# A gated delta rule in blocks of 32 tokens, its state held in 32x32 tiles, instead of blocks of 16 with a 128-wide state

## The chip, the core and the metric

The kernel runs on one NeuronCore of a Trainium2 chip. The metric is the time of one execution of the whole program on the device, in microseconds (us); the median of three runs of the kernel before is 3111.73 us (3104.69 to 3112.43).

## What is computed

The program is a stack of two small transformer layers on `x` of shape (2, 2048, 256): a delta-rule attention, a mixture of 8 experts, a softmax attention with 16 heads, and a gated feed-forward. Each adds to the residual. The change touches the first of them. Per batch row and head (16 heads, head width d = 16) it is a recurrence over 2048 tokens:

```
x_act = tanh(layernorm(x));  static = x_act @ W.T;  k = q = heads(x_act);  v = heads(static)
lam = sigmoid(lam_logit);    beta = eta * (1 - lam) / d
S = lam * S;  u = beta * (v_t - S^T k_t);  S = S + k_t u^T;  o_t = S^T q_t       # S is 16x16 per head
y = static + o;              x = x + layernorm(y) * gamma + beta_ln
```

## The kernel before, in words

The program is a row of phases, each a block of five instruction streams (SP issues DMAs, PE is TensorE, DVE VectorE, ACT ScalarE, POOL GpSimd) that ends before the next begins.

**Phase a** (`phase_a`, L74) works through 4096 tokens in 8 groups of 512. DVE makes the moments, ACT the tanh (L228), PE the transposes (L278), DVE copies them out (L178), PE makes `static` (L285) and, per head, the products of keys of neighbouring tokens (L296, the Gram products). L296 works in 32x32 tiles: each group issues 128 matmuls with 32x32 weights, one of every four in each quarter of the partitions. DVE scales them (L189), POOL adds two halves (L215); keys and values go to scratch `kv`, the products to `nn`.

**Phase t** (`phase_t`, L304) inverts, for each head and each block of 16 tokens, the unit triangular matrix made of those products, by forward substitution on DVE, in two halves of the sequence (`hf`), 15 steps of two instructions each (L350, L351). The result goes to scratch `tt` (L323). PE does nothing here.

**Phase d** (`phase_d`, L364) runs the recurrence. The sequence is 16 tiles of 128 tokens (`i`), each of 8 blocks of 16 (`n`), and both batch rows go side by side; so there are 128 steps, each of which needs the state that the step before left. One step on PE is `values` (L657, 8 matmuls: state times keys), in the first four steps of a tile `solve` for the next tile (L638, 8 matmuls), `fade_state` (L666, 4 matmuls, the decay of the state by an identity scaled with lam^16, 128x128) and `state` (L679, 8 matmuls, the update). Between them ACT copies the block's `u` from PSUM, scaled (L610), and DVE and ACT copy the state out of PSUM, two heads' diagonal 16x16 blocks each (L566, L613). The state `S` is 128 wide, with only its diagonal blocks filled. POOL multiplies the loaded keys by powers of lam (L469). When a tile is done, its raw `u` goes out to scratch `uu` and back in another layout (L428, L435), and POOL, DVE and ACT make `y`, its layer norm and the residual, and the moments for the next phase; the square roots are Newton steps on POOL (L476 to L481).

All matmuls of phase d are f32. The program emits each f32 matmul as two weight loads and two matmul instructions, so 8 matmuls stand in the trace as 16 records of MATMUL and 16 of LDWEIGHTS.

**Phases m, e, f** are the experts, the softmax attention and the last feed-forward. The change leaves them as they are, but for the square root of one layer norm that phase m now starts with. Each phase's instruction streams are written out in full (no loop) up to phase m; the later ones have loops.

The matmul that the change multiplies in number, in its form before (L657):

```
last = t_.matmul(psU[i % 2][group(b, qh), w, q2*4*d:(q2+1)*4*d], xt[p][:, i % 2, b, q, w], S[:, b, q], ...)
```

Of the kernel before, what the change touches and what calls it, by code (L numbers as in the profile page):

```python
# [73 lines left out]
def phase_a(nc, T, x_in, wT_in, eta_in, logit_in, kv, nn):  # L74

    X, ident, lam_c, nbeta, decay, push, ksq = T["X"], T["ident"], T["lam_c"], T["nbeta"], T["decay"], T["push"], T["ksq"]
    with ExitStack() as c:
# [4 lines left out]
        s_in = sb("s_in", [P, 2]); s_t = sb("s_t", [P, 3])  # L82
        pw = sb("pw", [P, C]); pwK = sb("pwK", [P, C]); cN = sb("cN", [P, C, C])
        mine = sb("mine", [P, 2, C]); odd = sb("odd", [P, 2]); pick = sb("pick", [P, C, C]); near = sb("near", [P, 2, C])
        st = sb("st", [P, GT, 6]); mv = sb("mv", [P, GT, 2])
# [3 lines left out]
        vs = sb("vs", [P, 2, GT, H, 2 * d]); sq = sb("sq", [P, GT * H, d])  # L89
# [3 lines left out]
        w_loaded = sem("w_loaded"); scal_loaded = sem("scal_loaded"); expz = sem("expz"); powers = sem("powers")  # L93
# [3 lines left out]
        v_done = sem("v_done"); v_kept = sem("v_kept"); k_kept = sem("k_kept")  # L97
        g_done = sem("g_done"); g_kept = sem("g_kept"); n_ready = sem("n_ready")
        v_stored = [sem(f"v_stored{i}") for i in range(2)]; n_stored = [sem(f"n_stored{i}") for i in range(2)]
# [3 lines left out]
        def _(sp):  # L103
            xt = x_in.rearrange("(n p) c -> p n c", p=P)
            sp.dma_start(s_in[:, 0:1], logit_in.to_broadcast([P, 1])).then_inc(scal_loaded, 16)
            sp.dma_start(s_in[:, 1:2], eta_in.to_broadcast([P, 1])).then_inc(scal_loaded, 16)
# [3 lines left out]
            sp.dma_start(wT[:], wT_in.rearrange("(k p) n -> p k n", p=P)).then_inc(w_loaded, 16)  # L110
# [3 lines left out]
            for g in range(NG):  # L114
                rows = slice(g * GTOK, (g + 1) * GTOK)
                sp.wait_ge(v_kept, g + 1)
                sp.wait_ge(k_kept, g + 1)
                sp.dma_start(kv[rows].rearrange("(j p) n -> p j n", p=P), vs[:, g % 2].rearrange("p j h n -> p j (h n)")).then_inc(v_stored[g % 2], 16)
                sp.wait_ge(n_ready, 4 * (g + 1))
                sp.dma_start(nn[rows].rearrange("(j p) n -> p j n", p=P),  # L120
                             na[:, g % 2].rearrange("p (j k) r o s -> p j (k r o s)", k=KC)).then_inc(n_stored[g % 2], 16)
            for par in range(2):
                sp.wait_ge(v_stored[par], NG // 2 * 16)
                sp.wait_ge(n_stored[par], NG // 2 * 16)

        @block.vector
        def _(dve):
# [3 lines left out]
            def constants():  # L131

                dve.wait_ge(expz, 1)
                ch.link(v.tensor_scalar(s_t[:, 1:2], s_t[:, 0:1], 1.0, None, ALU.add))
                ch.link(v.reciprocal(pw[:, 0:1], s_t[:, 1:2]))
                ch.link(v.tensor_scalar(s_t[:, 2:3], pw[:, 0:1], -1.0, 1.0, ALU.mult, ALU.add))
                ch.link(v.scalar_tensor_tensor(pwK[:, C - 1:C], s_t[:, 2:3], 1.0 / d, s_in[:, 1:2], ALU.mult, ALU.mult))
                v.memset(cN[:], 0.0)
                for n in range(1, C):
                    v.tensor_tensor(pw[:, n:n + 1], pw[:, n - 1:n], pw[:, 0:1], ALU.mult)  # L140
                    ch.link(v.tensor_tensor(pwK[:, C - 1 - n:C - n], pwK[:, C - n:C - n + 1], pw[:, 0:1], ALU.mult))
                v.tensor_scalar(nbeta[:], pwK[:, C - 1:C], -1.0, None, ALU.mult)
                v.tensor_copy(lam_c[:], pw[:, C - 1:C])
                for i in range(1, C):
                    v.tensor_copy(cN[:, i, 0:i], pwK[:, C - 1 - i:C - 1])
                dve.wait_ge(w_loaded, 32)
                of_chunk = ident[:].rearrange("p (c o t) -> p o t c", o=2, t=C)
                for o in range(2):
                    last = v.tensor_reduce(mine[:, o], of_chunk[:, o], AX.X, ALU.add)
                ch.link(last)  # L150
                last = v.tensor_reduce(odd[:], mine[:], AX.X, ALU.add)
# [3 lines left out]
                ch.link(v.tensor_tensor(pick[:, 0:2], mine[:], pwK[:].unsqueeze(1).to_broadcast([P, 2, C]), ALU.mult))  # L155
                v.tensor_reduce(push[:], pick[:, 0:2], AX.X, ALU.add, negate=True)
                ch.link(v.tensor_tensor(pick[:, 2:4], mine[:], pw[:].unsqueeze(1).to_broadcast([P, 2, C]), ALU.mult))
                v.tensor_reduce(decay[:], pick[:, 2:4], AX.XY, ALU.add).then_inc(powers, 1)
# [45 lines left out]
        def _(pool):  # L204
            g_ = nc.gpsimd
            for g in range(NG):
# [4 lines left out]
                g_.tensor_copy(vs[:, g % 2, :, :, 0:d].rearrange("p j h e -> p (j h) e"),  # L211
                               xa[:, g % 2].rearrange("p j (h e) -> p (j h) e", e=d)).then_inc(k_kept, 1)
# [5 lines left out]
        def _(act):  # L218
            a = nc.scalar

            def keys(g):
                act.wait_ge(stats, g + 1)
                if g >= 2:
                    act.wait_ge(k_kept, g - 1)
                    act.wait_ge(turned, g - 1)
# [28 lines left out]

            act.wait_ge(scal_loaded, 32)
# [1412 lines left out]
```

## Time and profile before

| | us |
|---|---|
| median of 3 runs | 3111.73 |
| the profiled execution | 3112.34 |
| its span (54761 instructions) | 3110.6 |
| PE busy | 2604.7 (84%) |
| DVE busy | 2040.7 (66%) |
| ACT busy | 1483.1 (48%) |
| POOL busy | 352.5 (11%) |

The page cuts the span in 40 slices; phases a, t and d are about the first ten of them. PE, PEld (weight loads), DVE, ACT and POOL are tenths of a slice in which the engine is busy, and PEclk the granted TensorE clock. The two slices without PE are phase t:

```profile
PE 5503777776599999499999999999999999996887
PEld 4403666665365555123323333232332323322666
DVE  6492222323355554499989899898998989972554
PEclk9656878888799999579999999999999999998999
```

A row of the timeline is start, length, engine, line, operation, tiles, partitions x elements and a count of merged instructions; in brackets stands the idle time before it with what ended it. "issue" there is idle time in which the engine waited for nothing that the profile shows.

### The profile page before, as it was taken

The numbers are of one execution on the slowest core, as the hardware profiler recorded it, in microseconds if no ns is written. First come the engines' busy times: TensorE is split into PE (matmuls) and PEld (weight loads), VectorE is DVE, ScalarE is ACT, GpSimd is POOL, SyncE is SP. The second block draws the span as 40 slices with busy tenths as digits, with TensorE's granted clock in tenths as the row PEclk, the third lists the DMA queues.
The fourth block names the chain that finished last, engine by engine and source line by source line (L and its number), as shares of the span: only waits on it lengthen the run. The fifth ranks groups of instructions, "written<-read, shape, count | busy, mean of one in ns | idle before, by whom it ended". The sixth has DMA issues, their size and how long they took to land. (4 is left out here: it accounts for less than half of the span.)

```text
span 3110.6 us, 54761 instructions
## 1 busy us (share of the span) xinstructions
PE 2604.7 (84%) x19232; PEld 1260.3 (41%) x19232; DVE 2040.7 (66%) x3952; ACT 1483.1 (48%) x1989; POOL 352.5 (11%) x866
## 2 busy tenths in 40 slices
PE   5503777776599999499999999999999999996887
PEld 4403666665365555123323333232332323322666
DVE  6492222323355554499989899898998989972554
ACT  3201323333133332136666666666666666675433
POOL 1300233333111122100000000000000000002000
PEclk9656878888799999579999999999999999998999
DMA  3413212121101121211100101001001001000000
GB/s 128 136 41 82 66 49 68 54 69 33 46 28 41 34 68 53 72 45 28 27 17 28 27 17 28 24 20 29 25 18 29 22 21 28 25 8 6 14 21 21
DMA packets 116946, 124.16 MB, mean 40 GB/s; under 512 B 28753, under 2 KB 96594, under 8 KB 116050
## 3 DMA queue, kind: packets, MB, share of 16 engines
q1 hardware_dynamic: 116690, 120.66, 13.6%
q8 instruction: 172, 2.82, 0.4%
q14 instruction: 84, 0.69, 0.1%
HBM read 74.04 MB, written 46.14 MB: 39 GB/s over the span
## 5 line engine op out<-in xcount | busy, mean ns | idle before, releaser
L1196 DVE TENSOR_REDUCE e_mx<-e_psM 128x1 f32<-128x512 f32 x2048 | 1315.8, 687 | 134.9 <-PE e_psM L1308 128.3
L1283 ACT ACTIVATE e_Pt<-e_psS 128x1024 f32<-128x1024 f32 x1024 | 992.7, 1021 | 530.1 <-PE e_psS L1317 526.8
L1308 PE MATMUL e_psM<-e_XS,e_QS 96*128 96x512 bf16 x2048 | 725.2, 394 | 34.8 <-DMA e_XS<-xp 24.2
L1317 PE MATMUL e_psS<-e_QS,e_XS 128*128 128x512 bf16 x2048 | 612.4, 381 | 16.0 <-issue 14.4
L1328 PE MATMUL e_psO<-e_Pt,e_Vh 128*32 128x512 f32 x4096 | 548.6, 608 | 0.7 <-ACT e_Pt L1283 0.7
L1308 PEld LDWEIGHTS e_psM<-e_XS,e_QS 96*128 96x128 bf16 x2048 | 198.0, 97 | 675.5 <-DVE e_mx L1196 473.2
L1317 PEld LDWEIGHTS e_psS<-e_QS,e_XS 128*128 128x128 bf16 x2048 | 197.8, 99 | 218.0 <-ACT e_Pt L1283 28.3
L566 DVE COPY d_S<-d_psS 16x128 f32<-16x128 f32 x256 | 71.9, 281 | 323.9 <-PE d_psS L679 321.6
L613 ACT ACTIVATE d_S<-d_psS 16x128 f32<-16x128 f32 x256 | 68.7, 268 | 258.7 <-PE d_psS L679 257.3
L666 PE MATMUL d_psS<-d_S,d_fade 128*128 128x128 f32 x1024 | 180.0, 329 | 0.0
L657 PE MATMUL d_psU<-d_S,d_xt 128*32 128x64 f32 x2048 | 66.8, 246 | 125.7 <-DVE d_S L566 125.4
L1258 POOL TENSOR_TENSOR e_M<-e_mneg,e_one 128x16 bf16<-128x16 f32 x32 | 7.1, 221 | 1452.8 <-DVE e_mneg L1201 1452.8
L959 ACT ACTIVATE m_sg<-m_psG 128x512 f32<-128x512 f32 x64 | 38.2, 597 | 279.8 <-PE m_psG L1015 279.8
L638 PE MATMUL d_psX<-tbd,d_kn 128*32 128x128 f32 x1024 | 53.0, 323 | 141.7 <-DMA tbd<-tt 141.7
L1328 PEld LDWEIGHTS e_psO<-e_Pt,e_Vh 128*32 128x32 f32 x4096 | 80.8, 108 | 215.8 <-issue 214.3
L666 PEld LDWEIGHTS d_psS<-d_S,d_fade 128*128 128x128 f32 x1024 | 152.1, 228 | 22.7 <-issue 17.8
L833 DVE SCALAR_TENSOR_TENSOR X<-m_psY,m_wt,X 128x256 f32<-128x256 f32 x256 | 106.2, 478 | 54.1 <-PE m_psY L1023 54.1
L822 DVE TENSOR_TENSOR m_hh<-m_psU,m_sg 128x512 f32<-128x512 f32 x64 | 44.3, 692 | 148.0 <-PE m_psU L1015 147.9
L1015 PE MATMUL m_psG<-m_xnT,m_wg 128*128 128x512 f32 x256 | 123.5, 605 | 0.3 <-issue 0.3
L1023 PE MATMUL m_psY<-m_wd,m_hh 128*128 128x256 f32 x512 | 121.0, 379 | 1.1 <-DVE X L833 1.1
L1015 PE MATMUL m_psU<-m_xnT,m_wu 128*128 128x512 f32 x256 | 121.5, 597 | 0.0
L1023 PEld LDWEIGHTS m_psY<-m_wd,m_hh 128*128 128x128 f32 x512 | 97.2, 190 | 41.5 <-issue 31.6
(212 smaller groups left out, 2396.6 us busy)
## 6 DMA issues: line engine op xcount, KB each, us to landing
e_QS<-qp SPq DMA_DIRECT2D x192, 64.0 KB, 2.5
e_XS<-xp SPq DMA_DIRECT2D x192, 64.0 KB, 2.5
kv<-a_vs SPq DMA_DIRECT2D x8, 1024.0 KB, 5.0
d_kn<-kv SPq DMA_DIRECT2D x32, 256.0 KB, 2.9
d_kg<-kv SPq DMA_DIRECT2D x64, 128.0 KB, 2.6
vx<-m_vst SPq DMA_DIRECT2D x8, 1024.0 KB, 6.7
e_Vh<-vx SPq DMA_DIRECT2D x32, 256.0 KB, 2.7
xp<-m_part SPq DMA_DIRECT2D x24, 256.0 KB, 2.5
```

The lines of the kernel that those rows point to most:

```text
L566: last = v.tensor_copy(*own_block(h))
L613: last = a.activation(*own_block(h), ACT.Copy)
L657: last = t_.matmul(psU[i % 2][group(b, qh), w, q2 * 4 * d:(q2 + 1) * 4 * d], xt[p][:, i % 2, b, q, w], S[:, b, q], start=(n == 0 and q2 == ...
L666: t_.matmul(psS[:, b, q, 0:4 * d], fade[:], S[:, b, q], start=True, stop=False, skip_group_check=True)
L833: v.scalar_tensor_tensor(xs, psY[:, j], wt[g % 2][:, j, e:e + 1], xs, ALU.mult, ALU.add).then_inc(y_used, 1)
L1015: last = t.matmul(o[k % 2][:], w[:, kc, e], xnT[g % 2][:, kc], start=(kc == 0), stop=(kc == KC - 1))
L1023: last = t.matmul(psY[:, j], hh[:, k % 2, j * P:(j + 1) * P], wd[:, k % NE], start=True, stop=True)
L1196: v.reduce_max(mx[r % 2][:, t, q:q + 1], psM[place(t * NQC + q) % MB][:], AX.X).then_inc(max_used, 1)
L1283: a.activation(Pt[kt % 2][:, half * 2 * QC:(half + 1) * 2 * QC], psS[half][:].rearrange("p a c -> p (a c)"), ACT.Exp, scale=float(d) ** -0 ...
L1308: t_.matmul(psM[at % MB][:], QS[r % RING][0:KR, t * P:(t + 1) * P], XS[r % RING][0:KR, q * QC:(q + 1) * QC], start=True, stop=True).then_i ...
L1317: last = t_.matmul(psS[half][:, q], XS[r % RING][:, kt * P:(kt + 1) * P], QS[r % RING][:, q0:q0 + QC], start=True, stop=True)
L1328: last = t_.matmul(psO[32 * j:32 * j + 32], Vh[r % 2][:, kt], Pt[kt % 2][:, j * QC:(j + 1) * QC], start=(kt == 0), stop=(kt == KT - 1))
```

## The change

It works in blocks of 32 tokens, so phase d has 64 steps; what it does in each part:

* **Phase a** also keeps the plain products of the second 16 tokens of a block with the first 16, scaled, in SBUF (`nO`, by ACT, `earlier`), and POOL writes the keys already multiplied by powers of lam (`kv`) and once more, with other powers, to a new scratch `kp`; POOL also adds the layer norm's bias to X here. The constants are made by doubling instead of one power at a time.
* **Phase t** inverts 16x16 blocks as before, then makes the off-diagonal 16x16 part of each 32x32 inverse as a product of three matrices on PE: 8 groups, each with 256 matmuls for `psA` and 256 for `psB`, all with 32 x 32 weights and 16 columns. Between the two, and after them, ACT copies PSUM out. ACT also transposes the solved blocks (`turn`), and there are two more trips through scratch (`t1`, `tn`).
* **Phase d** holds the state as one 32 x 16 tile per head, (`S` is 128 x 2 x 4 x 16), and every matmul is in 32x32 tiles: per step 32 for `solve`, 32 for `values`, 16 for `fade_state`, 32 for `state`. DVE copies out the state of batch row 0, ACT that of row 1.
* **The tail of phase d** drops one Newton run per tile; phase m makes all of these square roots at once on DVE at its start.

The core of the diff, phase t's new PE stream:

```
+            for m in range(NM):                       # NM = 8
+                s = m % 2
+                pe.wait_ge(l_loaded[s], 16 * (m // 2 + 1))
...
+                for h in range(H):
+                    for k in range(4):
+                        for r in range(4):
+                            cc = (r + k) % 4
...
+                            ins = t_.matmul(psA[32 * cc:32 * cc + 32, r, h * C:h * C + C], nO[rows, at:at + 2 * C], later[s][rows, cc, h * C:h * C + C], start=True, stop=True)
...
+                pe.wait_ge(f_loaded[s], 64 * (m // 2 + 1))
+                pe.wait_ge(a_kept, m + 1)
...
+                for h in range(H):
+                    for k in range(4):
+                        for cc in range(4):
...
+                            ins = t_.matmul(psB[32 * r:32 * r + 32, cc, h * C:h * C + C], first[s][rows, at:at + 2 * C], A[s][rows, r, h * C:h * C + C], start=True, stop=True)
```

the order of DMAs around it, on SP:

```
+            for hf in range(2):
+                solved(hf)            # waits t_ready; stores tt, then waits x_ready; stores t1 and tn's diagonal
+                load_group(4 * hf)
+                load_group(4 * hf + 1)
+                for k in range(4):
+                    m = 4 * hf + k
+                    store_low(m)
+                    if k + 2 < 4:
+                        load_group(m + 2)
```

ACT there does `turn(0)`, `keep(0)` to `keep(3)`, `turn(1)`, `keep(4)` to `keep(7)`. And phase d's steps:

```
-            for i in range(NI):
-                for n in range(NS):
-                    for b in range(B):
-                        values(i, n, b)
-                    if n < 4 and i + 1 < NI:
-                        for q in range(2 * (n % 2), 2 * (n % 2) + 2):
-                            solve(i + 1, n // 2, q)
-                    for b in range(B):
-                        fade_state(b)
-                    for b in range(B):
-                        state(i, n, b)
+            def values(n):
+                i, w = n // NS, n % NS
+                if w == 0:
+                    pe.wait_ge(x_kept, NS * (i + 1))
+                pe.wait_ge(s_kept, n + 1)
+                if n >= 1:
+                    pe.wait_ge(s_kept2, n)
+                for q in range(2):
+                    for k in range(4):
+                        for h in range(4):
...
+                            ins = t_.matmul(psUX[32 * g:32 * g + 32, h, at:at + d], xt[rows, i % 2, g // 2, 2 * (g % 2) + q, w], S[rows, g // 2, 2 * (g % 2) + q], start=True, stop=True)
...
+            for p in range(NS + 1):
+                solve(p)
+            for n in range(NN):                       # NN = 64
+                values(n)
+                if n < NN - 1:
+                    fade_state(n)
+                    state(n)
+                if n + NS + 1 < NN:
+                    solve(n + NS + 1)
```

the copies of the state:

```
-                    for h in range(2):
-                        last = v.tensor_copy(*own_block(h))
-                    last.then_inc(s_kept, 1)
+                    if n < NN - 1:
+                        dve.wait_ge(s_done, 4 * (n + 1))
+                        v.tensor_copy(S[:, 0].rearrange("p (f q) e -> p f (q e)", f=2), psS[:, 0:2, 0:2 * d]).then_inc(s_kept, 1)
```

## Rows read from the trace of the kernel before

**Rows 1.** Stretches: length, busy us (instructions) by engine, granted clock, DMA share, GB/s.
```profile
139.00:259.00 120.00, 0.00 (x0) 0.00 (x0) 99.29 (x62) 0.00 (x0) 8.50 (x33) 0.50 0.33 72
...
269.00:769.00 500.00, 367.48 (x6144) 309.51 (x6144) 143.54 (x503) 164.05 (x491) 156.31 (x465) 0.82 0.21 58
769.00:796.00 27.00, 0.00 (x0) 0.00 (x0) 6.70 (x26) 3.01 (x7) 14.89 (x46) 0.58 0.07 20
```

**Rows 2.** Timeline of phase d: one step of 16 tokens at full clock.
```profile
299.88 0.45 PE L657 MATMUL d_psU<-d_S,d_xt 128*32 128x64 f32 x16 [0.78 <-DVE d_S L566]
...
300.25 1.16 PE L666 MATMUL d_psS<-d_S,d_fade 128*128 128x128 f32 x8
300.40 0.37 ACT L610 ACTIVATE d_us<-d_psU,push 128x128 f32<-128x128 f32 x1 [0.26 <-PE d_psU L657]
...
301.34 0.69 PE L679 MATMUL d_psS<-d_us,d_kg 32*128 32x64 f32 x16
...
302.12 0.57 DVE L566 COPY d_S<-d_psS 16x128 f32<-16x128 f32 x2 [2.36 <-PE d_psS L679]
...
302.81 0.39 PE L657 MATMUL d_psU<-d_S,d_xt 128*32 128x64 f32 x13 [0.78 <-DVE d_S L566]
```

**Rows 3.** Timeline of PE in phase a: the Gram products of four groups.
```profile
33.20 2.15 PE L296 MATMUL a_psG<-a_xaM,a_xaT 32*32 32x64 f32 x199
37.36 0.79 PE L296 MATMUL a_psG<-a_xaM,a_xaT 32*32 32x64 f32 x57 [2.01 <-issue]
...
61.44 1.69 PE L296 MATMUL a_psG<-a_xaM,a_xaT 32*32 32x64 f32 x148
63.75 1.31 PE L296 MATMUL a_psG<-a_xaM,a_xaT 32*32 32x64 f32 x108 [0.62 <-issue]
...
74.07 2.67 PE L296 MATMUL a_psG<-a_xaM,a_xaT 32*32 32x64 f32 x250
79.10 0.31 PE L296 MATMUL a_psG<-a_xaM,a_xaT 32*32 32x64 f32 x6 [2.36 <-issue]
...
116.52 1.95 PE L296 MATMUL a_psG<-a_xaM,a_xaT 32*32 32x64 f32 x174
120.19 1.05 PE L296 MATMUL a_psG<-a_xaM,a_xaT 32*32 32x64 f32 x82 [1.73 <-issue]
```

**Rows 4.** Stretches of the first burst: columns as in rows 1.
```profile
33.20:35.35 2.15, 2.15 (x200) 1.95 (x199) 0.00 (x0) 1.97 (x2) 0.00 (x0) 1.00 0.05 19
35.35:37.36 2.01, 0.01 (x1) 0.00 (x0) 0.00 (x0) 0.00 (x0) 0.00 (x0) 1.00 1.00 374
```

**Rows 5.** DMA queues from 33.2 to 37.4 us.
```profile
q8 instruction: 1, 0.02, 1.3%
```

**Rows 6.** Page: engines (busy, share, instructions) and instruction queues (packets, MB, share).
```profile
PE 2604.7 (84%) x19232; PEld 1260.3 (41%) x19232; DVE 2040.7 (66%) x3952; ACT 1483.1 (48%) x1989; POOL 352.5 (11%) x866
...
q8 instruction: 172, 2.82, 0.4%
q14 instruction: 84, 0.69, 0.1%
```

**Rows 7.** Timeline: end of phase t, start and end of phase d.
```profile
200.49 48.18 SPq L323 DMA_DIRECT2D tt<-t_Tm  x4
...
259.31 0.82 SPq L411 DMA_DIRECT2D d_kn<-kv  x2
...
790.34 0.75 DVE L532 BATCH_NORM_STATS2 d_st<-X 128x6 f32<-128x256 f32 x2 [7.48 <-POOL X L497]
...
795.95 0.33 SPq L752 DMA_DIRECT2D m_gbias<-in_bias  x1
```

**Rows 8.** Groups by line: a copy of 128x1024 from PSUM by ACT.
```profile
L252 ACT ACTIVATE a_vs<-a_psV 128x1024 f32<-128x1024 f32 x8 | 8.2, 1023 | 14.3 <-PE a_psV L285 14.3
```

**Rows 9.** DMA issues: count, KB each, median us from issue to landing.
```profile
d_kn<-kv SPq DMA_DIRECT2D x32, 256.0 KB, 2.9
...
tt<-t_Tm SPq DMA_DIRECT2D x4, 1024.0 KB, 8.9
```

**Rows 10.** Timeline of PE in phase d: the same matmul at half and full clock.
```profile
268.99 3.64 PE L638 MATMUL d_psX<-tbd,d_kn 128*32 128x128 f32 x64 [135.34 <-DMA tbd<-tt]
...
290.45 0.63 PE L638 MATMUL d_psX<-tbd,d_kn 128*32 128x128 f32 x15
```

More of the change, by code:

```diff
@@ L265, in _ @@
                     square(g + 1)
+                earlier(g)
         @block.tensor
@@ L330, in _ @@
             g_.memset(Tm[:].rearrange("p f t h i -> p (f t h i)"), 0.0).then_inc(pchain, 1)
+            for i in range(2):
+                last = g_.memset(first[i][:, 4 * D:], 0.0)
+            last.then_inc(padded, 1)
             pool.wait_ge(pchain, 1)
             for hf in range(2):
+                if hf == 1:
+                    pool.wait_ge(z_stored, 16)
                 for t in range(C):
@@ L553, in of_output @@
                     dve.wait_ge(stats1, i)
-                moments(i, 0, Y[:, i % 2])
+                for b in range(B):
+                    last = v.bn_stats(st[0][:, b], Y[:, i % 2, b])
+                ch.link(last)
+                for b in range(B):
+                    last = v.bn_aggr(mv[:, b], st[0][:, b])
+                ch.link(last)
+                ch.link(v.tensor_scalar(ve[:], mv[:, :, 1], EPS, None, ALU.add))
+                v.tensor_scalar(mneg[:], mv[:, :, 0], -1.0, None, ALU.mult)
@@ L626, in _ @@
             t_ = nc.tensor
-            def solve(i, b, q):
-                if q == 0:
-                    if b == 0:
-                        pe.wait_ge(t_loaded[i % 2], 16 * CT * B * (i // 2 + 1))
-                    pe.wait_ge(kd_ready, B * i + b + 1)
-                    if i >= 1:
-                        pe.wait_ge(x_kept[b], 2 * i)
-                for h in range(4):
-                    hh = 4 * q + h
-                    last = t_.matmul(psX[b][32 * h:32 * h + 32, q], kn[:, i % RN, b, hh],
-                                     tbd[:, i % 2, b, :, hh * C:(hh + 1) * C], start=True, stop=True)
-                if q == QD - 1:
-                    last.then_inc(x_done[b], 1)
@@ L662, in fade_state @@
-            def fade_state(b):
-                for qh in range(2):
-                    q = slice(2 * qh, 2 * qh + 2)
-                    t_.matmul(psS[:, b, q, 0:4 * d], fade[:], S[:, b, q], start=True, stop=False, skip_group_check=True)
-            def state(i, n, b):
-                w = n // 2
-                if n == 0 and b == 0:
-                    pe.wait_ge(kg_loaded[i % 2], 16 * 4 * (i // 2 + 1))
-                if b == 0:
-                    pe.wait_ge(u_kept, NS * i + n + 1)
-                for q2 in range(2):
-                    for qh in range(2):
-                        q = 2 * qh + q2
-                        g = group(b, qh)
-                        last = t_.matmul(psS[:, b, q, 0:4 * d], kg[g, i % 2, w, q2 * P:(q2 + 1) * P], us[g, n % 2, q2 * 4 * d:(q2 + 1) * 4 * d], start=False, stop=True, skip_group_check=True)
-                if b == B - 1:
-                    last.then_inc(s_done, 1)
@@ new lines, in fade_state, with state @@
+            def fade_state(n):
+                for k in range(4):
+                    for h in range(4):
+                        g = (h + k) % 4
+                        rows = slice(32 * h, 32 * h + 32)
+                        ins = t_.matmul(psS[rows, g, 0:2 * d], fade[rows], S[rows, g // 2, 2 * (g % 2):2 * (g % 2) + 2].rearrange("p q e -> p (q e)"), start=True, stop=False, skip_group_check=True)
+                        if k == 3:
+                            ins.then_inc(faded, 1)
+            def state(n):
+                i, w = n // NS, n % NS
+                if w == 0:
+                    pe.wait_ge(kg_loaded[i % 2], 64 * (i // 2 + 1))
+                pe.wait_ge(faded, 4 * (n + 1))
+                pe.wait_ge(u_kept, n + 1)
+                for q in range(2):
+                    for k in range(4):
+                        for g in range(4):
+                            h = (g + k) % 4
+                            rows, at = slice(32 * g, 32 * g + 32), (4 * q + h) * d
+                            ins = t_.matmul(psS[32 * h:32 * h + d, g, d * q:d * q + d], kg[rows, i % 2, w, at:at + d], us[rows, i % 2, w, q, h], start=False, stop=True, skip_group_check=True)
+                            if q == 1 and k == 3:
+                                ins.then_inc(s_done, 1)
```

477 lines of the change are left out of this document (272 added, 205 removed).

## The prediction

> **What bounds the kernel now.** I read the page's engine rows first, then busy time by stretch, then the timeline of one step of the recurrence, and last the timeline of PE in phase a, because there stands the one piece of work that has the form that the change gives to everything else.
>
> Phase t (139 to 259 us) is DVE alone, PE does nothing [rows 1]. Phase d takes PE from 269 to 769 us: 500 us for 128 steps, 3.9 us a step, with 6144 matmul records, so 48 in a step, at a mean clock of 0.82 [rows 1]. One step is a ring: `values`, ACT's copy of `u` beside the fade, `state`, the copy of the state, and again `values`; at full clock it takes 302.81 - 299.88 = 2.93 us without a `solve` [rows 2]. So phase d is bound by latency: PE is never short of matmuls, it waits 0.78 us for the copied state and spends the rest on few, wide ones. Halving the steps attacks just that. The phases behind, from 796 us on, are not touched, and the recurrence is a chain, so what phases t and d gain or lose moves the end one for one.
>
> **What bounds many small matmuls.** The Gram products of phase a are 128 matmuls a group in 32x32 tiles, 256 records. They start at a record each 10.8 ns (2.15 us for 199) at clock 1.00 [rows 3, 4]. But no burst gets through: in all 8 groups PE stops once inside it, waiting for nothing that the profile shows, for 2.01, 2.17, 0.62, 2.36, 1.91, 2.08, 1.73 and 0.52 us; four of the eight stand in [rows 3]. The stop comes after a different number of records each time, so it is not a property of a tile or a bank. It is at full clock [rows 4], and one packet of the instruction queue falls into that time [rows 5]. The queue's packets are 2.82 MB / 172 = 16.4 KB [rows 6]. The program has 54761 instructions, and (2.82 + 0.69) MB over them is 64 bytes each, so a packet is 256 instructions, which is 128 pairs of a weight load and a matmul. From the stop at 63 us to that at 77 us lie 108 + 8 + 16 + 250 = 382 pairs [rows 3], three packets but for a few waits. I take it that PE ran out of code: it holds the packet that it works on and the next one, and asks for another only when it enters a new one. Then the time from entering a packet to having the next is readable: in the first burst the packet before the stop was entered 128 pairs earlier, at 33.20 + 71 x 0.0108 = 33.97, and work goes on at 37.36: 3.4 us. The same sum gives 3.7 us for the burst at 74.07 and 3.2 us for that at 116.52 [rows 3]; six of eight lie between 3.2 and 3.7, middle 3.44. The other two, of which 61.44 is one, give 2.1 and 2.0 us, but there the boundary lies only 20 pairs into the burst, so code had likely been asked for before it. So where code is consumed without rest, **a packet of 256 instructions costs 3.44 us (bounds 3.2 and 3.75), 27 ns a pair, not 10.8.**
>
> The page "Runtime: NRT & Kernel Launch" of the Trainium skill, section "Instruction fetch mechanics", says that crossing a 16 KiB boundary is mostly hidden and gives PE a buffer of 2048 instructions. By that rule the stops would not exist, and the change would come out as the first rival below does. The rows show a stop within every burst of 512 instructions, and I go by them.
>
> **Phase a.** Same matmuls. ACT gets four copies of 128x256 a group more, behind DVE's scaling, while DVE copies the next transposes; POOL gets some 6 us a group in which it was idle; the constants have some twenty short DVE instructions fewer. A group takes 14 us, ACT and POOL are mostly free in it. I take 0, bounds -3 and +10 (POOL's passes hold up DVE's, or delay PE's Gram products).
>
> **Phase t.** DVE's solves are the same: first half ready at 200.5, second at 247.6 [rows 7]. What is new comes behind. First half: stores of `tt` land 8.9 us after issue, at 209.5; ACT's transposing copy of 128x4096 is four of 1.02 us [rows 8], hidden beside it; then a store of `t1` and loads of 2.9 us [rows 9] with their issue: PE can start at 215. Now PE: 8 groups x 512 matmuls x 4 instructions = 16384, 64 packets. Half of it is 32 packets x 3.44 = 110 us, less the one and a half that are already there (5): 105, to 320. ACT's copies between (1.1 us each) fall into the waits for code. Then a bubble: in SP's queue and in ACT's the second half's stores and transpose stand behind the first half's last copy, so PE gets nothing until 1.3 (copy) + 3 (stores issued) + 8.9 + 2.9 + 2 (issue) = 18 us later, 338. Another 105 us: 443. Copy, four stores, landing: 449.5. Phase d's first DMA was issued some 2 us after the last landing before (248.7 + 8.9 against 259.3 [rows 7, 9]); now at 451.5. **Phase t: +192 us.**
>
> If code were never short, a half would be 4096 pairs x 10.8 ns = 44 us and 8 waits of 1.5 us for ACT = 56 us, and phase d would begin at 354: +95 us. That is the term's lower end.
>
> **Phase d.** Loads are fewer (no 32 pieces of `tbd` a tile): PE starts 5 us after the first DMA instead of 9.7, at 456.5. Instructions: `solve` 64 x 32, `values` 64 x 32, `fade` 63 x 16 and `state` 63 x 32 matmuls are 7120, x 4 = 28480, and about 300 waits: 28780, 112.4 packets. Before it were 6144 x 2 and some: 49. At 3.44 us and less one and a half packets: 381 us, 6.0 us for a step of 32 tokens where two steps of 16 took 7.8. PE done at 837.5. This holds as long as the ring takes less than code does. At full clock a step is 224 pairs x 10.8 = 2.4 us and some 0.9 us of exposed waits for ACT and DVE (0.78 and the like in [rows 2]): 3.3 us. At half clock the matmuls of `solve` took 57 ns a record against 24 [rows 10], so PE's part might double: 4.8 + 1.2 = 6.0 us, about level with code. I expect the low clock, as PE will stand still for half of the time, and little from it, at most +40 us.
>
> The tail behind PE's last matmul, 27 us up to phase m's first DMA [rows 1, 7], loses the last Newton run and its moments (from 791.3 to 795.6, 4.3 us), and the last state copies and the separate copy of raw `u` (2 us): 21 us. Phase m starts at 858.5. Its new square roots are 13 small DVE instructions beside the loads of weights, for which it waits anyway.
>
> **Sum.** 858.5 - 796 = +62.5 us on the profiled execution's 3112.3 us (0.6 above the median): 3175 us. In terms: phase t +192; phase d's PE part 381 against 500, -119; start -5; tail -6.
>
> **Rivals.** *Code keeps up* (the other side). The stops of phase a come from something else, for example from its full DMA engines (share 1.00 in that stop [rows 4]) that hold the packet up; phases t and d move less data (0.21 in d [rows 1]). Then phase d starts at 354, PE at 359, 64 steps x 3.3 = 211 and 5 first solves give 574, tail 21, phase m at 595: -201 us, 2911 us. It decides if a packet comes in under about 2 us. For it: two of eight bursts read 2.0. Against it: the first stop begins before that store's traffic, and the packet itself took only 1.3% x 16 x 4.2 = 0.87 us [rows 5]. Half way, 2.9 us a packet, gives 3175 - 0.54 x 175 = 3080. *The ring at half clock* is longer than code: 6.7 us a step, 3175 + 45 = 3220; for it [rows 10] and that waits and stops don't always overlap; against it that narrower matmuls may not double. *Product waits in phase t add to the stops*: 16 x 1 us, within the range. *The change does not do what it says*: no; instruction counts follow from the code.
>
> **Numbers.** Code-bound as summed: chance 0.75, its own range 3130 (3.2 us a packet) to 3235 (3.75). Ring at half clock: 0.08. Half way: 0.05. Code keeps up: 0.12. The range is 3090 to 3250. Faster or slower means by over 0.3%, about what a measurement of this kernel can tell: slower 0.81, same 0.02, faster 0.17.
>
> **What would show it.** Right: PE's timeline in phases t and d in bursts of about 128 pairs with gaps "issue" of 1.5 to 2 us, 170 or more packets more in the instruction queue, spaced 3.2 to 3.8 us; PE busy well under its share before; phase d's PE part near 380 us; phase t ending near 450. Wrong: bursts of 512 pairs without a gap, a step of about 3.3 us whose gaps end on ACT or DVE. If the gaps are there but a packet costs 2.5 us, the mechanism is right and its price is not.

## The result, and the profile after

The changed kernel takes 3277.39 us (median of 4 runs, 3275.47 to 3288.96), against 3109.82 us for the kernel before in the same session (3104.69 to 3112.43). The ratio is 1.0549, 95% interval 1.0520 to 1.0578: 5.5% slower. The forecast was 3175 us with 3090 to 3250 as its range. The sign was right, the time is 102 us beyond it and 27 us outside the range.

The page of the changed kernel: the header, engines (busy, share, instructions), PE and its granted clock in 40 slices, and the instruction queue (packets, MB, share). They answer to the page of before and to [rows 6].

```profile
span 3276.5 us, 86287 instructions
PE 2499.2 (76%) x35370; PEld 1198.3 (37%) x35520; DVE 1965.0 (60%) x3686; ACT 1428.0 (44%) x1766; POOL 306.6 (9%) x629
PE   4403233444429999949999999999999999997777
...
PEclk9655555555559999976999999999999999998899
...
q8 instruction: 299, 4.90, 0.6%
```

PE has nearly twice the records (35370 for 19232) and is busy for a smaller share. From slice 3 to 12 it is granted the lower clock throughout. The queue moved 299 packets for 172.

Stretches of the changed kernel, columns as in [rows 1]: the two halves of phase t's products, and phase d.

```profile
202.00:350.00 148.00, 46.78 (x4096) 43.06 (x4096) 46.05 (x30) 15.84 (x10) 0.00 (x0) 0.50 0.28 66
350.00:501.00 151.00, 46.81 (x4096) 43.14 (x4096) 0.00 (x0) 15.57 (x10) 0.00 (x0) 0.50 0.29 68
508.00:930.00 422.00, 178.85 (x13595) 158.43 (x13592) 51.36 (x224) 60.48 (x209) 80.17 (x209) 0.50 0.23 68
```

In phase d PE is busy for 178.85 of 422 us, where before it was busy for 367.48 of 500 [rows 1]. The timeline of PE in phase t shows what the rest is (start, length, operation, count, idle time before):

```profile
229.60 1.73 PE L488 MATMUL t_psA<-t_later,nO 32*32 32x16 f32 x147 [94.47 <-DMA t_later<-tt]
234.47 1.43 PE L488 MATMUL t_psA<-t_later,nO 32*32 32x16 f32 x128 [3.13 <-issue]
...
242.21 1.28 PE L488 MATMUL t_psA<-t_later,nO 32*32 32x16 f32 x109 [2.58 <-issue]
244.84 0.34 PE L501 MATMUL t_psB<-t_A,t_first 16*32 16x16 f32 x18 [1.35 <-ACT t_A L462]
245.97 1.43 PE L501 MATMUL t_psB<-t_A,t_first 16*32 16x16 f32 x128 [0.80 <-issue]
249.99 1.43 PE L501 MATMUL t_psB<-t_A,t_first 16*32 16x16 f32 x128 [2.58 <-issue]
...
347.58 1.31 PE L501 MATMUL t_psB<-t_A,t_first 16*32 16x16 f32 x113 [2.04 <-issue]
377.80 1.59 PE L488 MATMUL t_psA<-t_later,nO 32*32 32x16 f32 x143 [28.91 <-DMA t_later<-tt]
```

Bursts of exactly 128 records, which is 128 pairs, 256 instructions, one packet; between them PE stops and waits for nothing that the profile shows. A burst takes 1.43 us, 11.2 ns a record of 16 columns at the lower clock; in phase a a record of 64 columns took 10.8 ns at the upper one [rows 3, 4]. And the waits of PE in phase d, from 517 to 949 us (total, times, longest):

```profile
PE d_psUX L765 <- issue: 73.1, 31, 3.7
PE d_psUX L747 <- issue: 66.8, 31, 3.8
PE d_psS L791 <- issue: 57.4, 32, 2.2
PE d_psS L775 <- issue: 42.3, 17, 3.4
PE d_psUX L765 <- DVE d_S L677: 2.1, 4, 0.6
PE d_psS L791 <- PE d_psS L775: 1.9, 11, 0.2
```

240 of 432 us are waits for "issue", spread over all four kinds of products. The copy of the state by DVE is visible in 4 steps and costs 2 us in all. In the kernel before, from 269 to 769 us, PE waited for it in 127 of 128 steps:

```profile
PE d_psU L657 <- DVE d_S L566: 125.4, 127, 4.2
```

The copy of `u` does not show.

The queue's order on SP that matters, and phase m's first DMA:

```profile
209.34 3.00 SPq L369 DMA_DIRECT2D t<-t_N  x2
212.38 7.94 SPq L374 DMA_DIRECT2D tn<-t_Tm  x4
220.37 1.95 SPq L384 DMA_DIRECT2D t_later<-tt  x1
...
351.80 1.12 SPq L365 DMA_DIRECT2D tt<-t_Tm  x2
...
501.11 0.34 SPq L547 DMA_DIRECT2D d_kn<-kv  x1
...
969.80 0.33 SPq L860 DMA_DIRECT2D m_gbias<-in_bias  x1
```

Phase d's first DMA stands at 501.11 (259.31 before [rows 7]) and phase m's at 969.80 (795.95 before). From there to the end the changed kernel needs 2306.7 us, the one before 2314.7.

### The profile page after: what moved, and what is told of

Its sections match the earlier page's. It is cut to its first block and busy times, and to the rows that moved or that the text cites. A ratio compares the mean times of both kernels' runs of the same rounds, so it can differ in the third digit from the quotient of the medians.

```text
span 3276.5 us, 86287 instructions
## 1 busy us (share of the span) xinstructions
PE 2499.2 (76%) x35370; PEld 1198.3 (37%) x35520; DVE 1965.0 (60%) x3686; ACT 1428.0 (44%) x1766; POOL 306.6 (9%) x629
## 5 line engine op out<-in xcount | busy, mean ns | idle before, releaser
L1428 PE MATMUL e_psS<-e_QS,e_XS 128*128 128x512 bf16 x1898 | 580.0, 381 | 25.3 <-issue 14.9
L677 DVE COPY d_S<-d_psS 128x64 f32<-128x64 f32 x63 | 14.1, 224 | 388.7 <-PE d_psS L791 388.7
L488 PE MATMUL t_psA<-t_later,nO 32*32 32x16 f32 x4096 | 47.3, 218 | 196.0 <-DMA t_later<-tt 123.4
L747 PE MATMUL d_psUX<-d_tr,d_kn 32*32 32x32 f32 x4096 | 66.3, 245 | 82.8 <-issue 69.1
L765 PE MATMUL d_psUX<-d_S,d_xt 32*32 32x16 f32 x4096 | 62.4, 218 | 75.2 <-issue 73.1
L488 PEld LDWEIGHTS t_psA<-t_later,nO 32*32 32x32 f32 x4096 | 43.4, 135 | 199.5 <-issue 170.4
```

The lines of the kernel that those rows point to most:

```text
L488: ins = t_.matmul(psA[32 * cc:32 * cc + 32, r, h * C:h * C + C], nO[rows, at:at + 2 * C], later[s][rows, cc, h * C:h * C + C], start=True, ...
L747: ins = t_.matmul(psUX[32 * h:32 * h + 32, r, at:at + 32], kn[rows, i % RN, b, hh], tr[rows, i % 2, b, :, hh], start=True, stop=True)
L765: ins = t_.matmul(psUX[32 * g:32 * g + 32, h, at:at + d], xt[rows, i % 2, g // 2, 2 * (g % 2) + q, w], S[rows, g // 2, 2 * (g % 2) + q], s ...
L1428: last = t_.matmul(psS[half][:, q], XS[r % RING][:, kt * P:(kt + 1) * P], QS[r % RING][:, q0:q0 + QC], start=True, stop=True)
```

## The experiments

Two theories to begin with. **Code**: in phases t and d the end is set by how fast packets of 256 instructions come to PE, some 3.7 us each, whatever is computed. **The ring, or the matmuls**: the steps or the small matmuls themselves are slow, and the stops are a by-product. They are told apart by changing the number of instructions without the work, the work without the number, and the wait chain without either.

**t_bf16.** A bf16 matmul is one weight load and one matmul where an f32 one is two of each, so reading the upper half of each f32 operand in place halves phase t's instructions and adds none. What it leaves out is the lower 16 bits of both operands, so the off-diagonal part of the inverses is less exact. The same holds for every run with bf16 in its name; where `solve`, `values` or `state` are read short the output is off by 4 to 6%, so solve_bf16, all_bf16, one_copy_bf16 and lean_bf16 serve for timing alone.

```
+def upper(ap):
+    return ap.bitcast(BF16)[:, 1::2]
...
-  nO[rows, at:at + 2 * C], later[s][rows, cc, h * C:h * C + C]
+  upper(nO[rows, at:at + 2 * C]), upper(later[s][rows, cc, h * C:h * C + C])
-  first[s][rows, at:at + 2 * C], A[s][rows, r, h * C:h * C + C]
+  upper(first[s][rows, at:at + 2 * C]), upper(A[s][rows, r, h * C:h * C + C])
```

> The changed kernel, but the 4096 matmuls of phase t read only the upper 16 bits of their f32 operands, as bf16: each is then one weight load and one matmul instead of two and two, 8192 instructions less, 32 packets of 256. The copies, waits, DMAs and the number of matmuls stay. The output loses precision in the off-diagonal part of the inverses. Theory 'code' (PE waits for its instructions, some 3.74 us a packet there): phase t shorter by 32 x 3.74 = 120 us, 3277 - 120 = 3157. Rival 'passes' (PE's own work on the passes sets the time): 4096 passes less at 11 ns, -45 us, 3232. Rival 'waits' (copies by ACT, DMAs): no change, 3277.

Measured: 3153.89 us, ratio 1.0145 (1.0083 to 1.0207). Phase t has 32 packets for 64, and phase d starts at 385.01 for 501.11. PE in phase t:

```profile
230.86 1.50 PE L492 MATMUL t_psA<-t_later,nO 32*32 32x16 bf16 x147 [94.16 <-DMA t_later<-tt]
235.99 1.04 PE L492 MATMUL t_psA<-t_later,nO 32*32 32x16 bf16 x109 [3.64 <-issue]
238.46 0.25 PE L505 MATMUL t_psB<-t_A,t_first 16*32 16x16 bf16 x18 [1.43 <-ACT t_A L466]
239.44 1.19 PE L505 MATMUL t_psB<-t_A,t_first 16*32 16x16 bf16 x128 [0.73 <-issue]
```

A record takes 9.3 ns for 11.2, but the stops stay, and stay at 128 records. What fell is their number: phase d starts 116 us earlier for 32 packets, 3.6 us each. Code fits, within 3 us.

**solve_bf16.** The same for `solve` alone: 64 x 32 matmuls with 2 instructions for 4.

```
-  kn[rows, i % RN, b, hh], tr[rows, i % 2, b, :, hh]
+  upper(kn[rows, i % RN, b, hh]), tr[rows, i % 2, b, :, hh].bitcast(BF16)[:, :, 1::2]
```

> The changed kernel, but the 2048 solve matmuls of phase d read the upper 16 bits of their operands as bf16: 4096 instructions less, 16 packets. They are off the ring values - u - state - copy, since they work five steps ahead. The output loses precision. Theory 'code': phase d shorter by 16 x 3.95 = 63 us, 3214. Rival 'ring' (the latency of the dependent chain sets the step): no change, 3277, at most -64 x 0.35 = -22 us where solve stands before the next values.

Measured: 3216.17 us, 1.0345 (1.0279 to 1.0411). `solve` is not in the ring at all (its result is used in a later tile or step, not in the next `values`), and yet phase d is 63.9 us shorter for 16 packets fewer, 4.0 us each. Part of that is scatter: the four other kernels with 111 or 112 packets there take 458.5 to 463.4 us (the table below), and against them it is 54 to 59 us, 3.4 to 3.7 us each. A bound by the ring would have given nothing.

**all_bf16.** Phase t, `solve`, `values`, `fade_state` and `state`, all of them.

> The changed kernel with all matmuls of phase t and of phase d's recurrence reading the upper 16 bits as bf16; 22600 instructions less, 88 packets. The output loses precision. Theory 'code': phase t -120 us; phase d 56 packets x 3.8 = 213 us, then about level with the ring, so 225 instead of 442, -217; together 3277 - 337 = 2940, below the kernel before. Rival 'ring at half clock' (a step of 6 to 7 us is latency): phase d falls by the passes alone, at most -60, 3277 - 120 - 60 = 3097. Rival 'passes': 11300 passes x 11 ns = -124, 3153.

Measured: 2989.23 us, 0.9615 (0.9560 to 0.9671), 49 us more than expected. There are 56 packets in phase d, now 4.25 us apart. Part of the shortfall is that waits of the ring begin to show: in a window of 240 us of phase d PE waits 24.6 us for ACT's `u` and 9.8 us for the copied state. The other part was found only by one_copy_bf16 below.

**loop2.** Phase t's products from the second group on as a loop on PE: 7 rounds of the first two heads' 32 matmuls, then 32 once more, 260 instructions for 1024 a product; as many matmuls are executed as before. What it leaves out: heads 2 to 15 of these groups keep the first group's values.

```
+                if m == 0:
+                    heads_a(range(H), True)
+                else:
+                    with pe.Fori(0, H // 2 - 1) as j:
+                        heads_a(range(2), False)
+                    heads_a(range(2), True)
```

(`heads_b` likewise.)

> The changed kernel, f32 as it is, but in phase t, from the second group of tiles on, each product of 256 matmuls is a loop on PE: 7 rounds of the 32 matmuls of the first two heads and then the same 32 once more, so that the same number of matmuls of the same form is executed from 260 instructions instead of 1024; heads 2 to 15 of these groups keep the first group's values. Theory 'code, held': a jump back inside the packets that PE holds asks for nothing; 14 products x 3 packets less = 42 x 3.74 = -157, 3120. Theory 'code, asked again': each jump back makes PE fetch its packet again, about 3.3 us a round as the jump in phase e (2.3 us of 'issue' at each); 14 x 8 rounds x 3.3 = 370 us instead of 210, +160, 3437. Rival 'matmuls' (the stops come from the matmuls, their banks or their clock): no change, 3277, plus 84 short jumps.

Measured: 3182.01 us, 1.0235 (1.0171 to 1.0299). PE in phase t:

```profile
258.50 0.33 PE L489 MATMUL t_psA<-t_later,nO 32*32 32x16 f32 x17
260.73 7.28 PE L489 MATMUL t_psA<-t_later,nO 32*32 32x16 f32 x495 [1.90 <-issue]
269.43 7.45 PE L509 MATMUL t_psB<-t_A,t_first 16*32 16x16 f32 x512 [1.42 <-issue]
276.79 7.43 PE L489 MATMUL t_psA<-t_later,nO 32*32 32x16 f32 x512
```

This settles that the stops are for code. 512 records go through with no stop, at the same clock and with the same tiles, banks and operand sizes: what has been fetched already is executed again without a packet. The program has 257 packets, 42 fewer. All three expectations missed the time: the nearest, 3120 us, was for code alone, and it forgot that with 260 instructions a product PE's own 7.4 us are longer than the one packet it needs. A group takes 16.2 us for 29.9, phase d starts 92 us earlier.

**order_t.** SP's and ACT's queues put the second half's stores and transpose into the first half instead of behind it; not an instruction of PE changes.

```
-            for hf in range(2):
-                solved(hf)
...
+            solved(0)
+            load_group(0); load_group(1)
+            for m in range(NM):
+                store_low(m)
+                if m == 1:
+                    load_group(3)
+                    solved(1)
```

> The changed kernel, the same work; in phase t SP and ACT take the second half's stores, its transpose and its first loads right behind the second group of tiles instead of behind the last of the first half. PE stood 28.9 us between the halves (347.6 + 1.3 to 377.8). Theory 'code': this gap goes, the 64 packets follow one another, 3277 - 27 = 3250. Rival 'DMA': if the stores and loads of the second half slow the packets or the first half's loads, less than 15 us are gained, 3262 or more.

Measured: 3253.54 us, 1.0474 (1.0430 to 1.0518), phase d from 476.56: it starts 24.5 us earlier for a bubble of 28.9 us. The rest is of interest, as PE's instructions are the same. The moved stores now run beside PE's products, and there stops get longer, each inside a product, where PE's stream has no wait:

```profile
303.14 1.28 PE L490 MATMUL t_psA<-t_later,nO 32*32 32x16 f32 x111 [4.24 <-issue]
...
316.93 1.42 PE L503 MATMUL t_psB<-t_A,t_first 16*32 16x16 f32 x128 [5.88 <-issue]
```

The stretch from 300 to 317 us in order_t and, below it, in the changed kernel (columns as in [rows 1]; the last but one is the DMA share):

```profile
300.00:317.00 17.00, 3.11 (x265) 2.81 (x270) 0.00 (x0) 1.11 (x1) 0.00 (x0) 0.50 0.92 250
300.00:317.00 17.00, 7.04 (x624) 6.41 (x607) 0.00 (x0) 1.11 (x1) 0.00 (x0) 0.50 0.02 5
```

Three packets in a row start 6.33, 6.58 and 7.16 us before the next one, with the DMA engines 95 to 100% busy; at the same time the changed kernel's come every 3.4 to 3.9 us. Full DMA engines thus raise the price of a packet.

**wide.** `solve` back to 128 rows against a block-diagonal tile: 8 matmuls a step for 32, all f32.

```
-  for k in range(4):
-      for r in range(4):
-          t_.matmul(psUX[32*h:32*h+32, r, at:at+32], kn[rows, i % RN, b, hh], tr[rows, i % 2, b, :, hh], ...)
+  for h in range(4):
+      t_.matmul(psUX[32*h:32*h+32, p % 4, at:at+P], kn[:, i % RN, b, hh], tbd[:, i % 2, b, :, :, hh], ...)
```

> The changed kernel in f32, but solve in the form of the kernel before: 128 rows against a block-diagonal tile with 4 blocks of 32 tokens, 8 matmuls of 128 columns a step instead of 32 of 32 columns. 6144 instructions less, 24 packets; PE's array has more columns to stream, and 16 small DMAs a tile come back. Theory 'code': 24 x 3.95 = -95 us, and some 3 us for clearing the tile, 3185. Rival 'ring': nothing of solve is on the ring, no change. Rival 'columns' (wide matmuls at half clock cost what they cost in the kernel before, 57 ns a record, 0.9 us a step against 0.7): +10 us.

Measured: 3194.55 us, 1.0284 (1.0245 to 1.0323), 10 us more than code had it. 24 packets fewer, phase d 83.0 us shorter: 3.5 us each, though each of the new matmuls has four times the rows and four times the columns.

**lean.** `wide`, and the decay as well leaves PE: DVE does it in the same instruction as the copy of the state, for both batch rows; `fade_state` and ACT's copy are gone.

```
-  v.tensor_copy(S[:, 0]..., psS[:, 0:2, 0:2 * d])
+  s4 = S[:].rearrange("p b (f q) e -> p (b f) (q e)", f=2)
+  v.scalar_tensor_tensor(s4, s4, fade[:], psS[:, :, 0:2 * d], ALU.mult, ALU.add)
```

> As 'wide', and the decay of the state leaves PE: DVE makes S = decay * S + PSUM in one instruction for both batch rows where DVE and ACT copied one row each; the 16 fade matmuls of a step are gone. 4032 instructions less again, 15.75 packets; a step is then 288 instructions, 1.13 packets. All in f32. Theory 'code': 3185 - 62 = 3123 us, a step of 4.4 us. Rival 'ring': the ring has one DVE instruction of 128 elements instead of two of 64 side by side, and no matmul between values and state; no change from 'wide'. If the ring with its waits (3.3 us at full clock, up to 5 at half) is the longer one, 3150.

Measured: 3130.6 us (5 runs), 1.0075 (1.0050 to 1.0100), 8 us more than code had it. Phase d has 16 packets fewer than in wide and is 63 us shorter.

**lean_all.** `lean` with the edits of t_bf16 and order_t.

> As 'lean', with phase t's products on the upper 16 bits (t_bf16 took 123 us off) and phase t's order as in order_t. Some loss of precision in the off-diagonal part of the inverses. Theory 'code': 3123 - 123 - 25 = 2975 us, below the kernel before (3107). Rival: if the three savings are not independent, because fewer packets leave the waits for ACT and DMA bare, 3030.

Measured: 2994.09 us (2990.74 to 3002.22), 0.9647 (0.9617 to 0.9678): 3.5% faster than the kernel before and 8.6% faster than the changed one. It is 19 us slower than code had it (2975), which is nearer than the rival's 3030. It keeps the step of 32 tokens and all of phase d in f32, and needs 104 packets in phases t and d for 176. Only phase t's operands are read short.

**one_copy.** The split of the state's copy is named in the change, so it was tried by itself: DVE copies both batch rows in one instruction, ACT none.

```
-  v.tensor_copy(S[:, 0]..., psS[:, 0:2, 0:2 * d]).then_inc(s_kept, 1)        # DVE
-  a.activation(S[:, 1]..., psS[:, 2:4, 0:2 * d], ACT.Copy).then_inc(s_kept2, 1)   # ACT
+  v.tensor_copy(S[:]..., psS[:, :, 0:2 * d]).then_inc(s_kept, 1)             # DVE
```

> DVE copies the state of both batch rows in one instruction of 128x128, and ACT copies none of it. Theory (code bounds phase d): the ring is hidden behind PE's wait for code, so nothing that makes the state come 0.1 us earlier or later moves the end: 3277 us, within 5, with the instruction queue's packets as in the changed kernel less one or two. Rival (the split of the copy is a cost or a gain that the end feels): 63 copies more or less exposed by 0.06 to 0.2 us each, 3265 or 3290 us.

Measured: 3274.26 us (3270.32 to 3278.09), 1.0544 (1.0510 to 1.0577). Against the changed kernel that is -3 us with ranges that overlap: no difference that can be told. Which engine copies the state does not matter while PE waits for code.

**one_copy_bf16.** The same edit on top of all_bf16.

> The same single copy by DVE, in the kernel in which the products of phases t and d read only the upper 16 bits of their f32 operands (so 56 packets in phase d instead of 112). There the trace shows PE waiting for the copied state in 47 of 64 steps (9.8 us) and for ACT's u in 54 (24.6 us). Theory: the copy is now partly on the path: a copy of 128 columns takes about 0.28 us against 0.22, which gives +2 to +4 us on 2989 us; ACT is free 0.22 us a step sooner, which nothing waits for. Rival (the packets still bound): 2989 us, within 2.

Measured: 2956.09 us (2952.06 to 2959.72), 0.9512 (0.9481 to 0.9542). Neither expectation: 33 us faster than all_bf16. The copy is not the cause. Phase d is only 4.0 us shorter (264.5 for 268.5) and starts 2.3 us earlier; 24.5 us lie behind phase m's first DMA, where the two programs compute the same. Phase e, from its first DVE reduction to its last, takes 1504.5 us in all_bf16 and 1480.6 us in one_copy_bf16, so nearly all of it is there. In 1000 us of phase e, which runs as a loop, all_bf16 waits

```profile
PE e_psS L1432 <- issue: 27.3, 5, 5.6
```

and one_copy_bf16

```profile
PE e_psS L1427 <- issue: 11.5, 5, 2.7
```

Both stop once a round at the loop's jump, one for up to 5.6 us and the other for up to 2.7. So half of all_bf16's shortfall of 49 us was never in phase d. That a shift in the place of the loop's code did this is a guess (the two differ by one packet of 212); no run moved code alone.

**lean_bf16.** `lean_all` with `values` and `state` in half the instructions too.

> The lean kernel with all of its other edits (wide solve, fade on DVE, phase t in half the instructions and the better order), in which now the products of values and state too read only the upper 16 bits of their operands; solve stays f32. Packets in phase d fall from 71 to 39 or 40. Theory (a packet costs 3.8 to 4.0 us, waits of the ring hide behind it): phase d 300 - 32 x 3.9 = 175 us, end 2994 - 125 = 2869 us. Rival (waits of the ring, now about 0.5 us a step and no longer covered by stops, add to the packets): up to 64 x 0.5 = 32 us more, 2900 us. Rival (the ring alone bounds, 2.9 us a step as in the kernel before): 186 us + 30, 2910 us, with few stops by issue.

Measured: 2910.5 us (2904.05 to 2915.58), 0.9374 (0.9345 to 0.9403). PE's waits in phase d, 385 to 570 us:

```profile
PE d_psS L785 <- ACT d_us L731: 51.1, 62, 1.8
PE d_psUX L755 <- DMA d_tbd<-tn: 17.8, 14, 3.5
PE d_psUX L770 <- DVE d_S L691: 14.3, 17, 1.2
PE d_psUX L755 <- issue: 0.8, 1, 0.8
PE d_psUX L770 <- issue: 0.7, 2, 0.4
```

Here the bound has changed hands: 1.5 us of "issue" are left of 240. An undisturbed step takes 486.53 - 484.35 = 2.18 us at half clock:

```profile
484.35 0.32 PE L770 MATMUL d_psUX<-d_S,d_xt 32*32 32x16 bf16 x32
...
484.92 0.28 ACT L731 ACTIVATE d_us<-d_psUX 128x128 f32<-128x128 f32 x1 [1.63 <-PE d_psUX L770]
...
485.25 0.29 PE L785 MATMUL d_psS<-d_us,d_kg 32*16 32x16 bf16 x32 [0.57 <-ACT d_us L731]
...
485.87 0.35 DVE L691 SCALAR_TENSOR_TENSOR d_S<-d_S,fade,d_psS 128x128 f32<-128x128 f32 x1 [0.93 <-PE d_psS L785]
...
486.53 0.32 PE L770 MATMUL d_psUX<-d_S,d_xt 32*32 32x16 bf16 x32
```

PE's part of phase d takes 194.4 us, 3.0 us a step, because other waits come on top: the loads of `tbd` (17.8 us in the list above), and DVE and ACT later than in this step. The third rival came out: 2910 us, "few stops by issue", and 3.0 us a step for its 2.9. That it is met to the us is in part luck, as it was summed with 216 us for phase d and 300 us for lean_all's, where 226.8 and 317.9 us are the measured ones.

All of it in one table. The length of phase d runs from its first DMA to phase m's; what a packet fewer saved is worked out against the changed kernel's 468.7 us; "rest" is what follows (us, from the profiled run of each):

| kernel | packets in t | packets in d | phase d starts | length of d | us saved in d a packet fewer | rest |
|---|---|---|---|---|---|---|
| before | - | 49 | 259.3 | 536.6 | - | 2314.7 |
| changed | 64 | 112 | 501.1 | 468.7 | - | 2306.7 |
| one_copy | 64 | 112 | 495.0 | 459.0 | - | 2314.0 |
| order_t | 64 | 112 | 476.6 | 463.4 | - | 2305.9 |
| t_bf16 | 32 | 112 | 385.0 | 458.5 | - | 2305.5 |
| loop2 | 23 | 111 | 409.0 | 461.8 | - | 2305.8 |
| solve_bf16 | 64 | 96 | 499.9 | 404.8 | 4.0 | 2305.6 |
| wide | 64 | 88 | 497.3 | 385.7 | 3.5 | 2311.8 |
| lean | 64 | 72 | 495.8 | 322.7 | 3.7 | 2314.8 |
| lean_all | 32 | 72 | 364.3 | 317.9 | 3.8 | 2306.5 |
| all_bf16 | 32 | 56 | 383.3 | 268.5 | 3.6 | 2335.8 |
| one_copy_bf16 | 32 | 56 | 381.0 | 264.5 | 3.6 | 2311.3 |
| lean_bf16 | 32 | 40 | 364.3 | 226.8 | 3.4 | 2311.0 |

With the same or nearly the same code, phase d scatters from 458.5 to 468.7 us, and 468.7 is the longest of five. Against 458.5 us the prices fall by 0.1 to 0.6 us, most where few packets were taken away: wide's is then 3.0 us, lean_bf16's 3.2, the others' 3.4 to 3.5. The fall from 112 to 56 packets is close to a line; only at 40 does the ring bound.

## Why the prediction was wrong, and where it was right

**The step that failed is the price of a packet**, 3.44 us with 3.75 as its upper bound, and with it the one and a half packets that the sum took as already there. Counted as the queue delivers them, the packets of the changed kernel start 3.74 us apart in phase t (mean; 3.25 to 4.29) and 3.96 us apart in phase d. Term by term (us):

| term | predicted | measured | miss |
|---|---|---|---|
| PE starts in phase t | 215 | 229.60 | +14.6 |
| two halves of 32 packets | 105 + 105 | 119.3 + 118.2 | +27.5 |
| bubble between them | 18 | 28.9 | +10.9 |
| last matmul to phase d's first DMA | 8.5 | 5.1 | -3.4 |
| first DMA to PE, phase d | 5 | 6.2 | +1.2 |
| phase d's PE part, 112 packets | 381 | 442.2 | +61.2 |
| tail | 21 | 20.3 | -0.7 |
| phase m to the end | 0 | -8.0 | -8.0 |
| sum | | | +103.3 |

The profiled execution took 3278.66 us, 103.7 more than 3175. The three stretches of packets are 88.7 us of that. The price alone, 3.74 and 3.96 us for 3.44 over the 61 and 110.9 packets of the sum, makes 76 us. The other 13 us are the 1.5 packets, some 5 us, that it took off each of the three stretches: 32 x 3.74 = 120 and 112.4 x 3.96 = 445 us, with nothing taken off, are within 3 us of what was measured. At its start in phase t PE got through 147 records, 1.15 packets, before it stopped. Of the -8.0 us behind phase m's first DMA, 7 lie in phase m, ahead of phase e; why stays open.

Why it came out low can be read from the prediction's own sentence, "it holds the packet that it works on and the next one, and asks for another only when it enters a new one". From that the time was counted backward from a stop's end over 128 pairs. In the trace of before, the packet that ends a stop and the next one start 3.41, 3.78, 4.13, 3.81, 3.78 and 4.06 us apart in the six bursts that the prediction went by, mean 3.83 (5.71 and 5.42 in the other two, whose stops were 0.6 and 0.5 us): the quantity that was wanted was there to be read directly. In the changed kernel the parts of one period are: the packet's transfer, 0.9 to 1.5 us, mean 1.1; from its end to PE's first record, about 1.4 us; and from there to the start of the next packet mostly 1.1 to 2.0 us, in phase t and in phase d. The last part should have been near zero by the sentence, so the next packet isn't asked for right when PE enters one. What triggers it stays open. The clock does not explain it: phase a's stops at clock 0.93 to 1.00 had 3.8 us, phase t's at 0.50 had 3.7; nor do waits of the ring, which come to some 4 us in 432.

The 0.2 us a packet that phase d takes more than phase t go with the kernel's own loads and stores. Of 110 intervals in phase d, the 78 in which these kept the DMA engines busy for under 30% average 3.76 us, as in phase t; the 20 with 30 to 60% average 4.09 us and the 12 with more 4.95 us. That alone is a coincidence in time; order_t, which moved transfers and ACT's transpose but no instruction of PE, shows the effect itself at 95 to 100%. Not every load does it: in phase t four single intervals with 76 to 89% had 3.4 to 3.9 us, and what makes the difference is open. The prediction had full DMA engines only as what could explain the stops away, not as something that adds to a packet's price.

The page "Runtime: NRT & Kernel Launch" of the Trainium skill, section "Instruction fetch mechanics", gives a block of 16 KiB, 256 instructions; the trace agrees (4.90 MB / 299 = 16.4 KB, bursts of 128 pairs). It says too that the cost of a crossing is mostly hidden. The measurement differs, and decides: 240 of 432 us of phase d are that cost, since PE gets through a block in 1.4 us and a new one comes each 3.7 to 4.0. In phase d of before packets started 10 us apart.

**The size of the range** failed with it: its own upper end, 3235, was for 3.75 us a packet and no slack elsewhere (the sum gives 3228 for that), and both phase d's 3.96 and 25 us of SP's queue lie outside it.

**PE's start in phase t** (+14.6 us): the sum took the stores of `t1` and loads of 2.9 us and passed over what stands between them in SP's queue, the diagonal of `tn`. Its four DMAs take 7.94 us to issue, and `t1`'s two take 3.00, with nothing waiting in between. **The bubble** (+10.9 us) has the same cause, as the same stores are issued again; order_t won back 24.5 us by queue order alone.

**Right:** that PE would run out of code and phases t and d be bound by it (t_bf16, solve_bf16, loop2); the number of packets in t and d, 64 and 112.4 against 64 and 112; the low clock; the tail; that phase d gets shorter and phase t loses more than that. "170 or more packets more" was miscounted: the two phases have 176, but phase d had 49 before, and the page's 299 - 172 = 127 is what that leaves.

**The rivals.** *Code keeps up* and *half way, 2.9 us* fell: no packet interval was under 3.25 us in phase t. *The ring at half clock* fell too. Its 3220 us was the nearest time of all, but for the wrong reason: the ring costs 4 us of waits. It had 6.7 us a step; lean_all, in f32 with fewer packets, took 4.5 us a step, and where the ring was bared, in lean_bf16, an undisturbed step took 2.18 us. (Both have the fade on DVE, so the changed kernel's own ring was never seen bare.) The fear behind it, that a record takes twice the time at half clock, did not come true for 16 columns: 11.2 ns at clock 0.50, where the sum had 10.8 from rows at 1.00 [rows 3, 4]. (The 128-column matmuls of `solve` before did slow down [rows 10].) *Product waits in phase t* are 1.35 us and the like at each change of product, and what is left of the stop for code behind them is shorter for it (0.80 us for some 2.3): they add little or nothing.

## What to carry to other kernels

Before cutting a wide matmul into many small ones, count instructions: in straight code on this chip, 256 of PE's instructions (64 f32 or 128 bf16 matmuls) took 3.7 to 4.0 us on average, however small the matmuls, and up to 7.2 us beside full DMA engines. A change that halved the steps and took 176 packets for 49 lost by it. Look for bursts of 128 records with "issue" between them, and if they are there, save instructions (fewer and wider matmuls, the decay folded into a copy, one pass for four, a loop body that fits in what is held) and not busy time. Move large transfers out of such a stretch if they can go elsewhere. For the price of something periodic, measure the period, not a span counted back from one event.

## What the runs showed of the hardware

A loop on PE of 32 f32 matmuls, 128 instructions a round, runs at 14.5 ns a record for 512 records with no fetch and no stop (loop2). The page "Runtime: NRT & Kernel Launch" of the Trainium skill, section "Instruction fetch mechanics", says that a taken branch whose target is outside the two blocks at hand waits for a fetch. The traces agree on both sides: the small loop has no stop, while phase e's loop, whose round is 1024 pairs and so 8 blocks long, stops PE once a round.

That stop is not a constant: it was up to 2.7 us in one kernel and up to 5.6 in another with the same phase e, and phase e took 1504.5 us in the second and 1479.3 to 1484.5 us in all others. Phase m, which has no loop, differs too: from its first DMA to phase e's first reduction it is 501 us in six of the kernels and 508 us in the other seven, with the same work but for its new square roots. A few us in a comparison of two kernels of different code length may be this, and not the edit; what decides either is open.

A packet of 256 instructions came 6.3 to 7.2 us before the next while other transfers kept the DMA engines 95 to 100% busy, and 3.4 to 3.9 us at the same place without them (order_t against the changed kernel). The packet's own transfer took 0.9 to 1.5 us in either.

At clock 0.50 a record of a 16-column f32 matmul in 32x32 tiles takes 11.2 ns, hardly more than one of 64 columns at 1.00 (10.8 ns [rows 3, 4]); in bf16 at 0.50 it takes 9.3 ns.
